# Attention maxima computed ahead of their turn: a lead that grows by three units a turn in place of 24 units in the first turn

## The diff under test

The lead, which is how many units of the turn after next a turn computes, becomes 3 in the first turn, 6 in the second, and so on up to 24 in the eighth; it stays there until it ends at 0 in the last turn but one. The first eight turns so hold 51 units each, the next six 48, as before. With it goes the place of the turn item: in the first eight turns it stands behind the (48 minus the lead of the turn before) units of the next turn and three of the lead's. The base of a turn in the ring's counters comes from a running sum of the plans' lengths, as their lengths now differ, and the bank from the base.

```diff
@@ -933,14 +934,12 @@
 
         UNITS = [(h, i, half) for h in range(GH) for i in range(QT) for half in range(1 + (i >= QT // 2))]
         NU = len(UNITS)
-        HU = NU // 2
+        AHEAD, AHEAD_STEP = 24, 3
 
         KEYED = [(j, h, half) for j in range(QT) for h in range(GH) for half in range(j // (QT // 2), 2)]
         NK = len(KEYED)
         TURN_LATE = 3
         MAX_FIRST = 3
-        ROUND = NU + 3
-        assert NK % NBANK == 0 and ROUND % NBANK == 0 and HU % NBANK == 0
         LOADS = 12 * 16
 
         def keyed_until(j):
@@ -953,13 +952,15 @@
         def keys(i, half):
             return min((i + 1) * P - half * D, D)
 
-        def ring_base(G):
-
-
-            if is_first(G):
-                return NU + 1
-
-            return G * ROUND + (NU - 1 + HU - (HU if is_last(G) else 0))
+        def is_last(G):
+            return G == GROUPS - 1
+
+        def is_first(G):
+            return G == 0
+
+        def ahead(G):
+
+            return min(AHEAD_STEP * (G + 1), AHEAD) if G + 2 < GROUPS else 0
 
         def ring_plan(G):
 
@@ -967,8 +968,8 @@
             outputs = [("o", 0), ("o", 1)] if not is_first(G) else []
             plan = []
             if not is_last(G):
-                plan += [("max", u, 1) for u in UNITS[0 if is_first(G) else HU:]]
-                after_next = UNITS[:HU] if not isinstance(G, int) or G + 2 <= last else []
+                plan += [("max", u, 1) for u in UNITS[ahead(G - 1):]]
+                after_next = UNITS[:ahead(G)]
                 plan += [("max", u, 2) for u in after_next[:TURN_LATE]] + [("turn",)]
                 plan += [("max", u, 2) for u in after_next[TURN_LATE:]]
             return plan[:MAX_FIRST] + outputs + plan[MAX_FIRST:]
@@ -981,11 +982,15 @@
 
             return ring_base(G) + (0 if is_last(G) else MAX_FIRST) + 2
 
+        RING_BASE = list(itertools.accumulate((len(ring_plan(G)) for G in range(GROUPS)), initial=NU + 1))
+
+        def ring_base(G):
+
+            return RING_BASE[G]
+
         def ring_bank(G, n):
 
-            return ring[((ring_base(0) if is_first(G) else ring_base(1)) + n) % NBANK]
-
-
+            return ring[(ring_base(G) + n) % NBANK]
 
         LATENCY, PER_UNIT, O_WORK, O_AFTER, TURN_AFTER = 160, 70, 700, 1000, 800
 
@@ -1053,12 +1058,6 @@
             for G in range(GROUPS):
                 turn(G, G % NBUF, G // NBUF)
 
-        def is_last(G):
-            return isinstance(G, int) and G == GROUPS - 1
-
-        def is_first(G):
-            return isinstance(G, int) and G == 0
-
         def after(buf, cycle):
 
             return (buf + 1) % NBUF, cycle + (buf + 1) // NBUF
@@ -1183,7 +1182,7 @@
             pe.wait_ge(pool_ready, 3 * NBUF)
             turns(pe, turn)
             for n in (2, 3):
-                turn_o(ring_base(GROUPS - 1), n, ring_bank(1, n), n - 2, GROUPS - 1)
+                turn_o(ring_base(GROUPS - 1), n, ring_bank(GROUPS - 1, n), n - 2, GROUPS - 1)
 
         @block.scalar
         def _(act):
@@ -1323,7 +1322,7 @@
             take_turned(0, NU, ring[NU % NBANK])
             turns(dve, turn)
             for n in (2, 3):
-                outputs(ring_base(GROUPS - 1), n, ring_bank(1, n), n - 2, GROUPS - 1)
+                outputs(ring_base(GROUPS - 1), n, ring_bank(GROUPS - 1, n), n - 2, GROUPS - 1)
 
 
 class Shared:
```

More of the change, by code:

```diff
@@ L2 @@
+import itertools
 from contextlib import ExitStack
```

## The computation

```python
q = _apply_rotary(q, cos, sin)
k = _apply_rotary(k, cos, sin)
scores = jnp.einsum('bqhd,bkhd->bhqk', q, k) * scale
scores = jnp.where(causal[None, None], scores, jnp.finfo(scores.dtype).min)
probs = jax.nn.softmax(scores, axis=-1)
out = jnp.einsum('bhqk,bkhd->bqhd', probs, v).reshape(b, s, d)
```

## Baseline

| | |
|---|---|
| median time of three runs | 1143.91 us |
| the profiled execution, its span | 1142.62 us, 1140.8 us |
| busy PE, DVE, ACT | 1042.8, 777.6, 568.7 us |
| 768 ring matmuls (L1111) | 232.5 us, mean of one 346 ns |
| POOL's copy of V rows at the start of the last turn but one (L1232) | starts at 976.83 us |
| last copy of outputs on ScalarE (L1196), at the end of the last turn | starts at 1029.0 us |

### One profiled run, no edit

The page is one execution under the profiler, slowest core; times in us unless marked ns, Lnnn a source line. Parts: engine busy times, 40 slices in busy tenths (PEclk is TensorE's granted clock), DMA queues, the critical chain, the costliest instruction groups (busy, mean ns, idle before and its releaser), DMA issues. The chain is left out here.

```text
span 1140.8 us, 20896 instructions
## 1 busy us (share of the span) xinstructions
PE 1042.8 (91%) x6366; PEld 646.1 (57%) x6366; DVE 777.6 (68%) x2303; ACT 568.7 (50%) x1186; POOL 282.2 (25%) x514
## 2 busy tenths in 40 slices
PE   1799999999979999437999999999999999999998
PEld 1688788887858878312334444444443444437887
DVE  2667666776456666357888888888888888703464
ACT  1444445443313333202456767677666776783342
POOL 1244678443135666460000000000000000000131
PEclk7699999999989999756989999999999999999999
DMA  8500000000013333395224443333333444000012
GB/s 261 189 1 0 1 0 1 0 1 1 0 37 84 84 83 96 97 136 68 32 27 57 57 58 57 57 49 47 44 48 45 58 57 57 3 1 1 1 55 93
DMA packets 46019, 58.27 MB, mean 51 GB/s; under 512 B 12136, under 2 KB 24808, under 8 KB 45936
## 3 DMA queue, kind: packets, MB, share of 16 engines
q1 hardware_dynamic: 39360, 55.27, 24.6%
q10 hardware_dynamic: 6576, 1.99, 1.2%
HBM read 40.07 MB, written 16.78 MB: 50 GB/s over the span
## 5 line engine op out<-in xcount | busy, mean ns | idle before, releaser
L1207 ACT ACTIVATE att_probs<-att_scores 128x512 f32<-128x512 f32 (+3 forms) x768 | 327.9, 496 | 169.6 <-PE att_scores L1139 156.4
L1263 DVE CUSTOM_DVE_ANT_0 att_ring<-att_ring,att_behind 128x128 f32<-128x128 f32 (+3 forms) x512 | 247.7, 502 | 55.9 <-PE att_ring L1111 38.3
L1111 PE MATMUL att_ring<-att_k_rows,att_q_rows 96*128 96x512 bf16 (+3 forms) x768 | 232.5, 346 | 39.8 <-DMA att_k_rows<-k_parts 31.8
L1135 PE MATMUL att_scores<-att_q_rows,att_k_rows 99*128 99x512 bf16 (+3 forms) x768 | 225.3, 332 | 8.2 <-DMA att_q_rows<-att_neg_turned 3.7
L1267 DVE TENSOR_REDUCE att_part_max<-att_ring 128x1 f32<-128x512 f32 x256 | 175.9, 687 | 7.4 <-PE att_ring L1111 5.5
L1111 PEld LDWEIGHTS att_ring<-att_k_rows,att_q_rows 96*128 96x128 bf16 x768 | 66.1, 98 | 197.7 <-DVE att_part_max L1263 81.9
L1150 PE MATMUL att_o<-att_probs,att_v_rows 128*32 128x512 f32 (+3 forms) x1536 | 160.4, 497 | 0.0
L1232 POOL COPY att_v_rows<-v_then_o 128x512 f32<-128x512 f32 x16 | 9.9, 616 | 455.9 <-PE att_o L1150 455.9
L1135 PEld LDWEIGHTS att_scores<-att_q_rows,att_k_rows 99*128 99x128 bf16 x768 | 73.7, 98 | 77.3 <-ACT att_probs L1207 44.3
L1139 PE MATMUL att_scores<-att_ident_b,att_causal 128*128 128x128 bf16 x512 | 108.0, 220 | 0.0
L375 PE MATMUL ffn_y_bank<-w_hi,ffn_xt_lo 128*128 128x512 f32 x192 | 82.7, 430 | 1.6 <-DVE x L562 1.6
(11 more groups left out here) (170 smaller groups left out, 1855.8 us busy)
## 6 DMA issues: line engine op xcount, KB each, us to landing
att_q_rows<-q_parts SPq DMA_DIRECT2D x96, 128.0 KB, 4.5
att_k_rows<-k_parts SPq DMA_DIRECT2D x90, 128.0 KB, 7.6
q_parts<-qkv_parts SPq DMA_DIRECT2D x48, 128.0 KB, 2.3
k_parts<-qkv_parts SPq DMA_DIRECT2D x48, 128.0 KB, 2.3
x<-in_L_attn_data SPq DMA_DIRECT2D x4, 1024.0 KB, 11.5
out<-x SPq DMA_DIRECT2D x16, 256.0 KB, 2.0
v_then_o<-in_L_ffn_W_base SPq DMA_DIRECT2D x1, 1024.0 KB, 6.6
mask_in<-in_L_attn_mask SPq DMA_DIRECT2D x1, 1024.0 KB, 9.5
```

What stands on the lines that cost most here:

```text
L1111: nc.tensor.matmul(bank[:, 0:w], q_rows[buf][0:ROWS, h, i * P:(i + 1) * P], k_rows[buf][0:ROWS, h, half * D:half * D + w], start=True, sto ...
L1135: last = nc.tensor.matmul(bank[:, 0:z - a], k_rows[buf][0:ROWS + 3, h, j * P:(j + 1) * P], q_rows[buf][0:ROWS + 3, h, a:z], start=True, st ...
L1207: nc.scalar.activation(probs[j % 2][:, h, a:z], scores[n % NBANK][:, 0:z - a], ACT.Exp, scale=float(HD) ** -0.5).then_inc(exped, 1)
L1263: nc.vector.tensor_tensor_reduce(out=bank[:, 0:w], in0=bank[:, 0:w], in1=behind[:, D - w:D], scale=1.0, scalar=NEG, op0=ALU.add, op1=ALU.m ...
```

## Measured

Change in run time: +0.96%.

| | before | after |
|---|---|---|
| median | 1144.11 us (1142.79 to 1145.47) | 1155.29 us (1154.16 to 1155.75) |
| ratio after to before, 95% interval | | 1.0096, 1.0079 to 1.0114 |
| profiled execution, span | 1142.62, 1140.8 us | 1155.43, 1153.6 us |
| busy PE, DVE, ACT | 1042.8, 777.6, 568.7 us | 1047.5, 777.5, 566.8 us |

What follows compares the result with a forecast made beforehand. The prediction took TensorE to set the pace in a steady turn, with the ring of maxima beside it without much slack. 16.2 us added and 13.8 removed made 2.4 slower: 1146.3 us, between 1138 and 1154.

Steps and rivals of the forecast that it cites:

- first turn's tail, with the clock behind it: End of first turn: 10.3 us tail and 3.5 slow clock go; 4.0 wait for the transfer and 2.5 lower clock come.
- second turn: wait for the transfer; slow clock behind it: Second turn's end, where the transpose is item 50 of 53: 4.0 us wait, 1.0 for an even chance of lower clock.
- third turn: the same wait: Third turn: transpose three maxima earlier, at about 0.6 us each, so 2.0 us of the wait is left.
- 21 maxima in turns two to eight: The 21 maxima of the first turn's tail, now done in turns two to eight, cost 0.13 us each: 2.7 us.
- from the fourth on nothing: From the fourth turn on, the later transpose of the row maxima leaves no wait and adds nothing.
- 0.6 us a maximum as what may grow: Turns two to eight: VectorE's pace of 0.6 us for each of the 21, in place of 0.13, would add 10 us.

## Looking back

### Why the prediction had the direction right and the size wrong

The main cause of the measured 11.2 us is the work and the order of the first nine turns. Seven of them now hold 51 maxima (a maximum is one ring matmul and VectorE's reading of it) where 48 already fill the time beside the scores. And the transpose of the row maxima has moved from the middle of the second turn to its end, and in the turns behind it only step by step back, so that scores wait for its transfer and the turns run in a worse order. The first turn's tail (the 21 maxima behind its last value product) is gone as meant, which is worth 7.7 us by the traces. Against it stand 5.7 us for the 21 further maxima (with them left out the changed kernel took 1149.58 us in place of 1155.29), 6.8 us of waits and slow clock around the second and third turn, and 6.0 us by which turns four to nine are longer than before even without the further maxima. In the traces the attention ends 12.2 us later than before, and the sum is:

| | predicted | measured |
|---|---|---|
| first turn's tail, with the clock behind it | -13.8 + 4.0 + 2.5 = -7.3 | -6.7 - 1.0 = -7.7 |
| second turn: wait for the transfer; slow clock behind it | 4.0; 1.0 | 3.7; 1.3 |
| third turn: the same wait | 2.0 | 1.8 |
| 21 maxima in turns two to eight | 2.7 | 7.0 |
| turns four to nine, without further maxima | 0 | 6.0 |
| sum | 2.4 | 12.1 |

**Right: the first three turns.** The prediction said that 13.8 us of tail and slow clock go, and that a wait for the transfer and a slow clock come back. They did: the next turn's scores started 3.56 us after the last value product, where the wait ahead of the first turn had been 3.72, and 6.2 us at a granted clock of 0.52 followed. For the second turn the prediction took 1.0 us as an even chance of a lower clock; the clock did fall there, and it cost about 1.3.

One reading in it was off. It put 3.5 us of the old tail's cost down to slow clock. Before and after the change the second turn begins with about 6 us at half clock (start and end, length, busy PE, PEld, DVE, ACT, POOL, granted clock, DMA share, GB/s; first before, then after):

```profile
572.24:578.59 6.35, 6.08 (x23) 3.45 (x22) 4.66 (x17) 2.75 (x5) 0.00 (x0) 0.50 0.65 77
...
565.78:571.80 6.02, 6.02 (x22) 3.41 (x23) 2.90 (x10) 2.86 (x5) 0.00 (x0) 0.50 1.09 163
```

Yet without the wait at its end this turn took 33.3 us after the change and 34.3 before. So about 1.0 of the 3.5 us was not the clock; what it was, no run separates.

The Trainium skill, page "DMA: Bandwidth & Descriptors", section "Anatomy of one DMA — SWDGE (gpsimd) path", gives a fixed cost of about 2.0 us for one transfer on that path, most of it the confirmation of the last write. For the 24 KB of row maxima its formula makes an estimate of 2.1 us. Here SyncE issues the transfer, not GpSimd, and in the trace after the change 3.1 us pass from the end of VectorE's copy (562.66) to the scores (565.78), the issue included; the measurement decides.

```profile
562.44 0.22 DVE L1287 COPY att_neg_turned<-att_ring 96x128 bf16<-96x128 bf16 x1 [0.48 <-PE att_ring L1117]
```

**Wrong: the price of the 21 maxima.** The first step that failed is the term for them: "The last two turns, with 72 fewer than two steady ones, save about 9.4 us, so 0.13 us each: 2.7". The runs showed 5.7 us by the medians and 7.0 by the traces in its place. The 0.13 is an average over turns with little in the ring, and it was applied at a full one. The traces show the price rising with the load. The last turn, with none, takes 24.85 us; the one before, with 24, 27.44; a steady one, with 48, 30.79. That is 0.11 us for each of the first 24 and 0.14 for each of the next. With the old order and three repeated maxima in each of seven turns, a further one cost 0.34 us by the trace, 0.22 by the medians (the kernel took 4.7 us more). With the 21 left out, the change took 5.7 us less. The six of the second and third turns had hidden behind the transfer, so the other 15 had cost 0.47 us each by the trace and 0.38 by the medians; the first is near the pace of the old tail (21 in 10.2 us, 0.49 each), where VectorE alone set the time. The prediction had named 0.6 us a maximum as what may grow, 10 us more. With it its own sum would have been 1156 us, past the 1154 at which its range ended.

**Wrong: "from the fourth on nothing".** The second step that failed is that the later transpose costs nothing once its transfer is in time. Turns four to nine were 6.0 us longer than before even without the further maxima. Some 1.1 of it is the transfer, which was still late behind the fourth turn, and about 1.3 is one stretch of slow clock (3.4 us at half). The rest, about 3.6 us, fits what the later transpose does to the order, which two other kernels showed. With the old lead of 24 and the transpose put 12 maxima later, and nothing else changed, steady turns took 31.54 us in place of 30.79 and the kernel 9.6 us more. With a constant lead of 12, which puts the transpose at the same place, they took 31.53, and the 6 us won in the first turn were more than lost: 1148.5 us against 1143.9. In both, no turn waited for the transfer.

The order comes from `woven`, the kernel's own model of the engines by which it interleaves the two streams. It holds the ring back before the transpose for the small steps that make the row maxima; with a later transpose more of the ring's matmuls come to stand near the turn's end. In those two kernels one of them stands between the last two value products, and there 0.46 of the 0.74 us a turn are lost. Where the other 0.3 is lost was not separated. In the change without the further maxima, up to two stand behind the last product; in the change itself 3 to 5, and some wait there for VectorE's banks. How the 3.6 us divide over the change's turns, whose orders all differ, stays open, and so does whether another order with the same place of the transpose would avoid them: none was run.

**Two explanations were set against each other, and neither held alone.** One held that the maxima find no room and cost 10 us, the other that the late transpose does it and they cost 2.7. It was both: 5.7 us for the maxima, the transfer and the clock in the first three turns about as forecast, and the order as a third part that neither had priced.

### What to carry to other kernels

Work that runs beside a busy stream has no single price: here it rises from 0.11 us a maximum in an empty turn, over 0.14 and 0.2 to 0.5 in a full one, to 0.49 in the tail where the second engine sets the pace. Take the price at the margin, from the place where the load is already as high as it will be, and not from stages that have less of it. If a schedule has one item with a chain behind it (small steps, a transpose, a transfer), its place is part of the load: it can cost even when its result comes in time (0.74 us a turn here), in part at least because other work is pushed to the stage's end. A tail that stands once can be cheaper, as here, than spreading the same work over stages that are full.

### What the runs showed of the hardware

A wait of 3.6 us on TensorE between two busy stretches was enough, in all of the 13 turns that had it in a kernel with the lead held at 3 (the transpose then stands at the end of every turn), to bring the granted clock from full to half for 3.4 or 6.8 us. By estimate about 1.3 us are lost for each 3.4: without the wait these turns took 32.1 to 33.3 us, where they take 30.8 at full clock. That kernel took 70 us more than the kernel before (one run), of which the waits themselves are only 50, though the first turn's tail of 10.2 us was gone: a repeated short wait costs well over its own length. The gaps of 0.8 to 1.8 us behind the change's third to eighth turns brought such a stretch in one of six, and with the 21 maxima left out one of 1.75 us did.
